# Cross attention of a six-stage decoder: shared PSUM bank pairs, maxima subtracted inside the score matmul, queries split into parts up front

**Trace summary.** One profiled execution on the slowest core, in us unless ns is written; L12 is line 12 of the kernel. 1 busy time (PEld: TensorE's weight loads), 2 busy tenths in 40 slices (PEclk: granted clock), 3 DMA queues, 4 the chain that ended last, 5 costly groups with the idle time before them and its releaser, 6 DMA issues. The chain is left out here.

```text
span 780.1 us, 15259 instructions
## 1 busy us (share of the span) xinstructions
PE 608.3 (78%) x5952; PEld 443.9 (57%) x5952; DVE 404.2 (52%) x1076; ACT 279.5 (36%) x658; POOL 234.2 (30%) x393
## 2 busy tenths in 40 slices
PE   5799996729882589579994807888878768999993
PEld 5678785415551356458873602443333348999993
DVE  2457575164863145634554717666565132556655
ACT  0322221313433033343341402655456413444441
POOL 1023333331554645332443731324223110001111
PEclk9999997756975599789996955999799867999997
DMA  9000000000001000010120082313220000000001
GB/s 324 28 1 1 0 2 1 31 20 2 4 2 65 4 0 1 21 41 3 44 83 1 15 247 60 82 42 83 41 41 2 1 1 1 1 1 1 0 1 54
DMA packets 24944, 26.40 MB, mean 34 GB/s; under 512 B 1200, under 2 KB 22576, under 8 KB 24240
## 3 DMA queue, kind: packets, MB, share of 16 engines
q1 hardware_dynamic: 24880, 25.50, 11.2%
HBM read 17.90 MB, written 7.54 MB: 33 GB/s over the span
## 5 line engine op out<-in xcount | busy, mean ns | idle before, releaser
L2175 DVE TENSOR_REDUCE arena<-ps 128x4 f32<-128x1024 f32 x64 | 77.5, 1224 | 63.6 <-PE ps L1995 63.6
L2127 ACT ACTIVATE arena<-ps 128x512 f32<-128x512 f32 x128 | 69.4, 595 | 51.8 <-PE ps L2021 51.8
L2328 ACT ACTIVATE arena<-ps,arena 128x256 f32<-128x256 f32 x128 | 53.6, 470 | 66.1 <-PE ps L2286 66.1
L148 POOL TENSOR_TENSOR arena<-arena,w 128x2 f32<-128x2 f32 x48 | 9.4, 196 | 226.0 <-DVE arena L136 225.9
L2296 PEld LDWEIGHTS ps<-arena 128*128 128x128 f32 x512 | 66.9, 192 | 3.2
L2286 PE MATMUL ps<-xT,arena 128*128 128x256 f32 (+1 forms) x256 | 67.9, 391 | 0.0
L2296 PE MATMUL ps<-arena 128*128 128x128 f32 x512 | 67.2, 275 | 0.0
L2398 DVE SCALAR_TENSOR_TENSOR arena<-ps,arena 128x128 f32<-128x128 f32 (+1 forms) x128 | 38.9, 346 | 46.1 <-PE ps L2296 44.8
L317 PE MATMUL ps<-xT,arena 128*128 128x256 f32 (+3 forms) x256 | 60.1, 394 | 2.5 <-ACT arena L412 2.5
L317 PEld LDWEIGHTS ps<-xT,arena 128*128 128x128 f32 x256 | 50.3, 199 | 9.6 <-ACT arena L412 2.9
L1995 PE MATMUL ps<-arena 48*128 48x256 bf16 x256 | 36.0, 309 | 21.6 <-DMA arena<-a_stacks 17.0
(11 more groups left out here) (309 smaller groups left out, 1213.3 us busy)
## 6 DMA issues: line engine op xcount, KB each, us to landing
arena<-a_stacks SPq DMA_DIRECT2D x32, 192.0 KB, 4.0
a_stacks<-arena SPq DMA_DIRECT2D x8, 384.0 KB, 2.6
arena<-in_w SPq DMA_DIRECT2D x1, 2260.0 KB, 10.3
a_stacks<-arena SPq DMA_DIRECT2D x8, 256.0 KB, 2.7
arena<-in_w SPq DMA_DIRECT2D x1, 1221.0 KB, 7.3
xT<-in_xT SPq DMA_DIRECT2D x1, 1024.0 KB, 6.5
arena<-in_taps SPq DMA_DIRECT2D x1, 1024.0 KB, 8.6
ctxT<-in_ctxT SPq DMA_DIRECT2D x1, 1024.0 KB, 13.6
```

The source lines that it names most:

```text
L2127: act.activation(self.E[:, Q % 2, 2 * (r % 2) + i, :, :], PS[:, self.EXP_BANK + i, :].rearrange("p (c t) -> p c t", c=NT), ACT.Exp, scale= ...
L2175: dve.tensor_reduce(mx[:, :, :, r], PS[:, k:k + 2, :].rearrange("p i (c k) -> p i c k", c=NT), AX.X, ALU.max).then_inc(self.mx_done, 1)
L2328: ins = act.activation(self.h[:, n % 4, j, :], PS[:, n % 2, j * T:(j + 1) * T], ACT.Relu, bias=w("b1")[:, c:c + 1])
```

**Starting point.**

| | us |
|---|---|
| median of 3 runs | 784.95 (782.31 to 785.88) |
| profiled execution, its own time | 781.94 |
| span of the profile | 780.1 |
| busy in the span: TensorE matmul (PE) | 608.3 |
| busy: VectorE (DVE) | 404.2 |
| busy: ScalarE (ACT) | 279.5 |
| busy: GpSimd (POOL) | 234.2 |
| first maximum's matmul of cross attention | at 465.25 |
| first exponential's matmul | at 477.58 |
| last exponential on the chain of waits | at 616.41 |

**Task.**

```python
q = (query @ wq.T + bq).reshape(B, SQ, H, HD).transpose(0, 2, 1, 3)
k = (key @ wk.T + bk).reshape(B, -1, H, HD).transpose(0, 2, 1, 3)
v = (value @ wv.T + bv).reshape(B, -1, H, HD).transpose(0, 2, 1, 3)
scores = jnp.einsum('bhqd,bhkd->bhqk', q, k) / jnp.sqrt(jnp.asarray(HD, q.dtype))
attn = jax.nn.softmax(scores, axis=-1)
ctx = jnp.einsum('bhqk,bhkd->bhqd', attn, v)
ctx = ctx.transpose(0, 2, 1, 3).reshape(B, SQ, D)
return ctx @ wo.T + bo
```

**Change tried.** The third matmul of each exponential score is gone: the three bf16 parts of the maxima are copied by small DMAs into three more rows of the query stack, and the matching rows of the key stack hold -1, so that the score matmul (51 rows) subtracts the maxima itself. The key buffer is filled with -1 by one GpSimd memset ahead of the keys' work, in place of a smaller memset, and a selector cast goes. Maxima (two heads), exponentials (now two heads in one ScalarE instruction) and transposed maxima take three PSUM bank pairs in turns in a fixed order of use; the maxima run 14 pairs ahead instead of 10. Two banks serve the mixed values and small work of two elements in turns. Values are multiplied half a quad per round. All four query projections, and the splits into parts, are done before the first maximum, by ScalarE and VectorE instead of GpSimd. Four slots instead of three hold stacks; the first four key stacks are fetched during retention, and the queries' DMAs are issued ahead of the load of the experts' weights. Shortened to its core:

```diff
+A_SPLIT = 3
 A_ROWS = len(A_Q_PARTS) * A_DH
 A_STACKS = A_HEADS // 2
+A_PAIRS = B * A_STACKS
 A_QUAD = 4
 A_QUADS = A_HEADS // A_QUAD
+A_HALVES = A_QUADS * NT
 A_COLS = 32
 A_CHUNKS = 4
-A_SLOTS = 3
+A_SLOTS = 4
+A_LEAD = A_STACKS + 6
+A_TURN = 4
+A_TURNS = 3
+
+
+def uses_of_banks():
+
+    uses = [("max", M) for M in range(A_LEAD)] + [("turn", 0)]
+    for k in range(A_PAIRS):
+        uses.append(("exp", k))
+        if k + A_LEAD < A_PAIRS:
+            uses.append(("max", k + A_LEAD))
+        if k % A_STACKS == A_TURN and k // A_STACKS + 1 < B:
+            uses.append(("turn", k // A_STACKS + 1))
+    return uses
 
 
 class CrossAttention(Sublayer):
-    MAX_BANK, EXP_BANK, PV_BANK, MISC_BANK = 0, 4, 6, 7
-    AHEAD = 2
-    Q_STEPS, M_STEPS = 4, 4
+    PROJ_BANK, PV_BANK = 4, 6
...
-        self.parts = sb("a_parts", [P, 2, 3, C], BF16)
-        self.vtok = sb("a_vtok", [P, TILES, P])
+        self.parts = sb("a_parts", [P, A_CHUNKS, A_SPLIT, C], BF16)
+        self.vtok = env.ctok
...
-        pool.memset(self.msplit[:, :, :, :, :], 0.0).then_inc(self.m_zero, 1)
+        pool.memset(self.KS[:, :, :, :], -1.0).then_inc(self.windows, 1)
...
+    def stack_in(self, sp, kq, b):
+
+        slot, S = b % A_SLOTS, (self.KS, self.QS)[kq]
+        for i in range(2):
+            src = self.env.st_dram[kq, i, :, :, :, b:b + 1, :].rearrange("r d c a t -> (d c) r (a t)")
+            sp.dma_start(S[64 * i:64 * i + A_ROWS, slot, :, :], src).then_inc(self.st_in[slot], 16)
...
+    def queries_sp(self, sp):
+        for m in range(A_CHUNKS):
+            sp.wait_ge(self.q_split, m + 1)
+            self.parts_out(sp, 1, m, m, self.q_out)
+            if PAIR * m < A_SLOTS:
+                sp.wait_ge(self.q_out, A_OUT * (m + 1))
+                for b in range(PAIR * m, PAIR * (m + 1)):
+                    self.stack_in(sp, 1, b)
+
+    def sp(self, sp):
+
+        def maxima_in(b):
+            sp.wait_ge(self.mT_done, b + 1)
             for i in range(2):
-                src = self.env.st_dram[kq, i, :, :, :, b:b + 1, :].rearrange("r d c a t -> (d c) r (a t)")
-                sp.dma_start(S[64 * i:64 * i + A_ROWS, slot, :, :], src).then_inc(self.st_in[slot], 16)
-
-    def sp(self, sp):
-        for m in range(A_CHUNKS):
-            sp.wait_ge(self.q_split, self.Q_STEPS * (m + 1))
-            self.parts_out(sp, 1, m, 1, self.q_out)
-            sp.wait_ge(self.q_out, A_OUT * (m + 1))
-            for b in range(PAIR * m, PAIR * (m + 1)):
-                if b >= A_SLOTS:
-                    sp.wait_ge(self.s_up, A_HEADS * (b - A_SLOTS + 1))
-                self.stacks_in(sp, b)
+                for s in range(A_SPLIT):
+                    row = 64 * i + A_ROWS + s
+                    first = s * A_HEADS + i * A_STACKS
+                    sp.dma_start(self.QS[row:row + 1, b % A_SLOTS, :, :],
+                                 self.mrow[first:first + A_STACKS, b % PAIR, :]).then_inc(self.m_in, 16)
+
+        maxima_in(0)
+        sp.wait_ge(self.q_out, A_OUT * A_CHUNKS)
+        for b in range(B):
+            if b + 1 < B:
+                maxima_in(b + 1)
+            if b + A_SLOTS < B:
+                sp.wait_ge(self.s_up, A_STACKS * (b + 1))
+                for kq in range(2):
+                    self.stack_in(sp, kq, b + A_SLOTS)
...
-        def queries(m):
-
-            def step(ins, k):
-                ins.then_inc(self.q_split, 1)
-                pool.wait_ge(self.q_split, self.Q_STEPS * m + k)
-
-            x = self.proj[:, :]
-            C = x.shape[1]
-            parts = [self.parts[:, 1, i, :] for i in range(3)]
-            pool.wait_ge(self.proj_done, m + 1)
-            if m:
-                pool.wait_ge(self.q_out, A_OUT * m)
-            step(pool.tensor_tensor(parts[0], x, one.broadcast_to([P, C]), ALU.mult), 1)
-            step(pool.tensor_tensor(x, x, parts[0], ALU.subtract), 2)
-            step(pool.tensor_tensor(parts[1], x, one.broadcast_to([P, C]), ALU.mult), 3)
-            step(pool.tensor_tensor(parts[2], x, parts[1], ALU.subtract), 4)
...
+        def banks(kind, i):
+
+            n = self.nth[kind, i]
+            if n >= A_TURNS:
+                kind, i = self.uses[n - A_TURNS]
+                if kind == "max":
+                    pe.wait_ge(self.mx_done, i + 1)
+                elif kind == "exp":
+                    pe.wait_ge(self.e_done, i + 1)
+                else:
+                    pe.wait_ge(self.mT_done, i + 1)
+            return 2 * (n % A_TURNS)
...
-        def exp_head(b, r, i):
-
-            N = A_HEADS * b + 2 * r + i
-            rows, slot = self.place(i), b % A_SLOTS
-            S = PS[:, self.EXP_BANK + i, :]
-            if N >= 2:
-                pe.wait_ge(self.e_done, N - 1)
+        def exp_pair(N):
+
+            b, r = divmod(N, A_STACKS)
+            slot = b % A_SLOTS
+            if r == 0:
+                pe.wait_ge(self.m_in, 16 * 2 * A_SPLIT * (b + 1))
+            k = banks("exp", N)
+            rows = lambda i: self.place(i, A_ROWS + A_SPLIT)
             for c in range(NT):
-                pe.matmul(S[:, c * T:(c + 1) * T], self.KS[rows, slot, r, c * P:(c + 1) * P], self.QS[rows, slot, r, :],
-                          start=(c == 0), stop=False, skip_group_check=True)
-            pe.matmul(S, self.selb[rows, A_STACKS * i + r, :],
-                      self.mrow[rows, b % PAIR, :].unsqueeze(1).broadcast_to([A_ROWS, NT, T]),
-                      start=False, stop=True, skip_group_check=True).then_inc(self.s_up, 1)
-
-        def value_quad(b, q):
-
-            Q = A_QUADS * b + q
+                for i in range(2):
+                    ins = pe.matmul(PS[:, k + i, c * T:(c + 1) * T], self.KS[rows(i), slot, r, c * P:(c + 1) * P],
+                                    self.QS[rows(i), slot, r, :], start=True, stop=True)
+            ins.then_inc(self.s_up, 1)
+
+        def value_half(h):
+
+            b, n = divmod(h, A_HALVES)
+            q, c = divmod(n, NT)
             f, j = divmod(q, 2)
-            if q == 0:
+            if n == 0:
                 pe.wait_ge(self.v_set, b + 1)
-                if b:
-                    pe.wait_ge(self.o_copy, b)
-            pe.wait_ge(self.e_done, A_QUAD * (Q + 1))
-            for c in range(NT):
-                for m in range(A_QUAD):
-                    ins = pe.matmul(PS[A_COLS * m:A_COLS * (m + 1), self.PV_BANK, f * T:(f + 1) * T],
-                                    self.V[:, b % PAIR, c, A_QUAD * f + m, A_COLS * j:A_COLS * (j + 1)],
-                                    self.E[:, Q % 2, m, c, :],
-                                    start=(q == 0 and c == 0), stop=(j == 1 and c == 1), skip_group_check=True)
+                if b >= PAIR:
+                    pe.wait_ge(self.y_done, b - 1)
+                else:
+                    pe.wait_ge(self.q_split, PAIR + b + 1)
+            pe.wait_ge(self.e_done, A_STACKS * b + 2 * q + 2)
+            for m in range(A_QUAD):
+                ins = pe.matmul(PS[A_COLS * m:A_COLS * (m + 1), misc(b), f * T:(f + 1) * T],
+                                self.V[:, b % PAIR, c, A_QUAD * f + m, A_COLS * j:A_COLS * (j + 1)],
+                                self.E[:, (A_QUADS * b + q) % 2, m, c, :],
+                                start=(n == 0), stop=(j == 1 and c == 1), skip_group_check=True)
             ins.then_inc(self.pv_up, 1)
...
+        for m in range(A_CHUNKS):
+            self.turned.pe(pe, PAIR * m, PAIR * (m + 1))
+            project(m)
+        for M in range(A_LEAD):
             max_pair(M)
         turn_max(0)
-        for b in range(B):
-            pe.wait_ge(self.mT_done, b + 1)
-            for r in range(A_STACKS):
-                exp_head(b, r, 0)
-                exp_head(b, r, 1)
-                M = A_STACKS * (b + 1) + r + self.AHEAD
-                if M < A_STACKS * B:
-                    max_pair(M)
-                if r == 0 and b:
-                    value_quad(b - 1, A_QUADS - 1)
-                if r == 1 and b in (1, 3):
-                    project((b + 3) // 2)
-                if r % 2 == 0 and r:
-                    value_quad(b, r // 2 - 1)
-                if b:
-                    if r == 2:
-                        turn_mixed(b - 1)
-                    if r == 4:
-                        turn_context(b - 1)
-                    if r == 6:
-                        project_out(b - 1)
-            if b + 1 < B:
+        for N in range(A_PAIRS):
+            b, r = divmod(N, A_STACKS)
+            exp_pair(N)
+            if N + A_LEAD < A_PAIRS:
+                max_pair(N + A_LEAD)
+            if r == A_TURN and b + 1 < B:
                 turn_max(b + 1)
-        value_quad(B - 1, A_QUADS - 1)
+            if N >= 2:
+                value_half(N - 2)
+            if b:
+                if r == 3:
+                    turn_mixed(b - 1)
+                if r == 5:
+                    turn_context(b - 1)
+                if r == 7:
+                    project_out(b - 1)
...
```

(179 more changed lines are left out.)

84 lines of the change are left out of this document (33 added, 51 removed).

**After the run.** The kernel now needs 4.1% less time.

The changed kernel takes 751.64 us (median of 4 runs, 750.17 to 755.29) against 784.03 us before: ratio 0.9593, 95% interval 0.9549 to 0.9638. The profiled execution took 750.57 us, its span is 748.8 us against 780.1.

A forecast was written before the change was run, and what follows sets the result against it. Turn-taking of two exponential banks held the loop, with VectorE the floor afterwards; loop -36, start +3, retention +1, less 1 for doubt, gave 31 us gained: 754 us, range 738 to 771.

The forecast's parts named there:

- the price of the selector's matmuls: In the loop: removing 128 matmuls frees 35.7 us busy, 4.5 us an element, leaving TensorE near 9.7 of 14.17 us.
- What bounds the loop: Loop: before, turn-taking of two exponential banks with no engine full; after, VectorE the floor at 11.46 us an element.
- The element's time: Loop: 14 us an element instead of 17.30, or 1.75 us a round; fifty rounds with maxima give 87.5 us.
- The 14 last rounds: End of the loop: fourteen rounds without maxima at about 1.1 us each, 15.4 us in all.
- The rows of maxima: Loop: six DMA issues at about 0.47 us and a landing up to 4 us may just miss the next element.
- The start: Ahead of the loop: 3 us lost between retention and loop, plus perhaps 1 us in retention.
- Retention's end to the first maximum: Ahead of the loop: split off GpSimd and query write apart from the weights start the maxima some 8 us earlier.
- Fourteen maxima ahead and the first rows: Before the first exponential: four more maxima cost 5 us; turn, copy and DMAs of first rows about 6.
- the fill of the key buffer: In retention: the key memset costs perhaps 1 us.
- The feared fall of the clock: Loop: TensorE at half clock for most of it, element some 22 us, time near 805 us; slower had chance 0.04.

**Why the total came out as predicted, though the price of the selector's matmuls was wrong.**

**The main cause.** The kernel became 32 us faster mostly because its loop's hand-over of PSUM banks between TensorE, ScalarE and VectorE became wider. The loop goes through eight batch elements, each in eight rounds of two heads. From the first to the last exponential it took 99.3 us instead of 137.8, and an element at full clock 12.56 us instead of 17.30. With two shared bank pairs instead of three the kernel took 768.35 instead of 751.64 us, its span of exponentials grew by 15.6 us, and its element took 15.06. With two pairs, zero matmuls in the selector's place, one exponential per head and whole quads of values (four heads at once, every second round) together it took 774.65 us, the span grew by 24.6 us, and the element took 16.50. The other 13.9 us of the loop were not isolated. The trace of before has 13.7 us in which TensorE stood between two elements, for the single bank of small work and for the copy of the turned maxima; in the changed kernel these two waits are gone and 8.0 us of waiting for rows of maxima have come in. Two query projections have also left the loop, and the loop of before ran at a granted clock of 0.92 instead of 0.94. How the 13.9 us divide among these was not tried. For the third pair, the trace agrees with the Trainium skill, "Perfetto Trace Analysis", section "Matmuls", which has independent matmul groups rotate through PSUM banks so that reading one overlaps the next: TensorE's waits for a pair to be read were 1.6 us with three pairs and 17.5 us with two.

**What bounds the loop: right for before, not for after.** The prediction said that no engine was full and that turn-taking of banks held the loop. The kernel with two pairs bears that out, though of the 63.6 us that VectorE was said to wait in the loop 44.5 lie in it. After the change VectorE was to be the floor. It is busy 11.41 of 12.56 us and TensorE 11.66; what closes the element in the chain of waits is the way of the next element's rows of maxima, from TensorE over ScalarE and six DMAs back to TensorE.

**The selector's matmuls: the step that failed.** The selector is the third matmul of each exponential score, which is gone. The prediction took its 35.7 us of recorded busy time as TensorE's time, 4.5 us an element, and had it leave the path. The recorded durations overlap: two such matmuls on different halves of the rows, each recorded with about 0.38 us, hold TensorE for 0.22 us, so 64 rounds at full clock are 14 us, 1.7 an element. The Trainium skill, "TensorE: Matmul & The Clock Gate", section "Part 3: Packing small matmuls — row/col tiling", says that matmuls on different row groups run concurrently; the trace agrees, with those 0.22 us for two. What they are worth depends on the kernel around them. In the kernel before they lay on the path: without them two rounds at full clock took 3.47 us instead of 3.90. Yet taking them out of it, and nothing else, brought 1% (a median of 778.70 us), while the granted clock came out lower. Put back as zeros into the changed kernel they took it to 756.25 us, 4.6 us more but with executions that overlap, its loop 3.3 us more and its element 0.6, as TensorE's other waits shrank from 9.6 to 3.8 us. Likewise TensorE was to fall to 9.7 us busy in an element; it shows 11.66.

**The element's time: right in kind, a little long.** An element was expected to take 14 us. At full clock it is 12.56 us; with slow-clock stretches the mean is 13 us (81.4 us for the 50 rounds with maxima, from 484.0 to 565.4, that is 1.63 us a round and not 1.75). The 14 last rounds, which have no maxima left to compute, were put too short, 1.1 us for 1.28 (565.4 to 583.3). The two misses cancel in part: about 99 us came for 103 predicted.

**The rows of maxima: right in kind, both sizes off.** The six DMAs that carry an element's maxima to its query stack were to miss the next element narrowly, with 0.47 us to issue each and up to 4 us to land. They take 0.64 us each to issue, the last mostly lands 1.77 us after its issue began, and TensorE waits 1.1 us an element for them.

**The start: two terms right, one off.** Retention's end to the first maximum shrank by 9.9 us (8 predicted): the write of the queries' parts took 2.73 instead of 9.18 us, now that the weights are loaded after it, and their splitting takes 2.0 us on the chain of waits instead of 4.4 on GpSimd. Fourteen maxima ahead and the first rows cost 9.8 us (11 predicted). But the fill of the key buffer, put at 1 us, came with 5.9 us more in retention: it takes 6.92 us on GpSimd, and TensorE's key projections wait for its end. With that wait left out the kernel took 745.09 us. The wait itself delays the projections by 0.6 us; the rest came with the granted clock, 0.81 instead of 0.87 from the fill to retention's end. The kernel with two bank pairs has the same wait, and there the stretch ran at 0.87 and lost nothing, so what lowers the clock stays open.

**The feared fall of the clock: not seen in the loop.** The way to slower was TensorE at half clock for most of the loop. Its granted clock there was 0.94, against 0.92 before.

**The closeness of the total is in part luck.** In the profiled executions the loop gained 38.5 us where 36 were predicted, and the stretch between retention and loop gained 0.5 where 3 were to be lost; against that retention lost 5.9 where 1 was predicted, and the stretch after the last exponential lost 1.8.

**What to carry to other kernels.**

Do not price a matmul that is taken out by the busy time of its line: look in order of time at when the next group starts, and at whether TensorE waits there at all. Where two engines read PSUM behind one in-order TensorE, count the pairs of banks in flight; here the third pair was worth 16.7 us, and 2.5 us of an element at full clock against 0.6 for all its selector matmuls. Compare an edit at like granted clocks as well as by its median: one that shortened each round by 0.22 us gave about half of that back as the clock fell. A large fill moved to an idle engine deserves a look if another engine's first instruction waits for it: see whether the granted clock changes behind it, beside the wait itself.

**What the runs showed of the hardware.**

- A GpSimd fill of 128x8192 bf16 took 6.92 us, one of 128x512 bf16 0.52 and one of 128x2560 f32 2.24, so it grows with the elements a partition.
- Sending eight 512-byte rows into one partition took SyncE 0.64 us of issue for each DMA, more than the 0.47 us of one that fetches a 192 KB stack.
- With the selector's matmuls taken out of the kernel before, executions followed the mean granted clock: 771.93 us at 0.854, 779.3 at 0.837, 783.49 at 0.834. Less work on TensorE came there with a lower clock than the 0.846 to 0.862 of the kernel before, and with it went part of the gain: at 0.848 it took 774.05 us, where the kernel before took 792.46. The Trainium skill, "TensorE: Matmul & The Clock Gate", section "What's actually happening", has the clock throttled by default and released by activity. The runs fit that, but less work alone does not decide it: the changed kernel, also without these matmuls, ran its loop at 0.94.
